# Opening of a fused attention and gated-FFN kernel: 16+2 idle products, x normalised by two engines, other banks and order

**Trace summary.** The page is one execution under the profiler, slowest core; times in us unless marked ns, Lnnn a source line. Parts: engine busy times, 40 slices in busy tenths (PEclk is TensorE's granted clock), DMA queues, the critical chain, the costliest instruction groups (busy, mean ns, idle before and its releaser), DMA issues.

```text
span 150.9 us, 5296 instructions; the slowest of 8 cores (149.1 to 150.9 us)
## 1 busy us (share of the span) xinstructions
PE 141.9 (94%) x1969; PEld 106.3 (70%) x1969; DVE 127.3 (84%) x332; ACT 121.6 (81%) x263; POOL 114.7 (76%) x159
## 2 busy tenths in 40 slices
PE   6999798899899999999999999999999999999980
PEld 2353366478768887888688868886888878984670
DVE  3688999998979897989898989898989867769673
ACT  3148889888889897999799889979997999950482
POOL 0468999999869999999899999975798983005162
PEclk9999999999999999999999999999999999999998
DMA  4899575799756860783088018702950000000002
GB/s 104 204 193 211 156 155 138 177 219 230 169 154 137 205 185 23 165 203 90 4 199 191 2 30 193 167 1 63 213 119 2 4 0 4 4 0 0 4 0 70
DMA packets 13001, 16.56 MB, mean 110 GB/s; under 512 B 1776, under 2 KB 8560, under 8 KB 12976
## 3 DMA queue, kind: packets, MB, share of 16 engines
q1 hardware_dynamic: 12688, 16.10, 46.8%
q10 hardware_dynamic: 288, 0.13, 0.3%
HBM read 5.60 MB, written 0.26 MB: 39 GB/s over the span
## 4 chain that ended last, share of the span: by engine, by line
PE 71%; ACT 12%; DVE 5%; DMA 4%; issue 3%; POOL 1%; POOLq 0%; SPq 0%; DVEq 0%; ACTq 0%
PE st_ps L742 8%; PE st_ps L744 6%; PE s_ps L714 5%; PE s_ps L847 5%; PE o_ps L778 5%; PE o_ps L774 5%; PE o_ps L775 5%; ACT p_f L985 4%; ACT p_hi L988 4%; PE s_ps L716 4%; DMA qs_all<-q_hi 4%; PE o_ps L915 4%; PE misc_ps L598 3%; PE misc_ps L614 3%; PE misc_ps L611 3%
## 5 line engine op out<-in xcount | busy, mean ns | idle before, releaser
L1374 POOL TENSOR_TENSOR p_lo<-p_f,p_hi 128x448 f16<-128x448 f32 (+1 forms) x73 | 76.2, 1066 | 9.6 <-ACT p_hi L988 9.4
L1140 DVE TENSOR_REDUCE part_max<-s_ps 128x1 f32<-128x512 f32 (+1 forms) x80 | 53.9, 684 | 1.4 <-PE s_ps L714 0.3
L985 ACT ACTIVATE p_f<-st_ps 128x448 f32<-128x448 f32 (+1 forms) x80 | 46.8, 585 | 7.9 <-PE st_ps L745 7.4
L988 ACT ACTIVATE p_hi<-st_ps 128x448 f16<-128x448 f32 (+1 forms) x80 | 47.2, 590 | 0.0
L742 PE MATMUL st_ps<-qs_all,ks_all 128*128 128x512 f16 (+7 forms) x128 | 32.9, 285 | 0.6 <-ACT p_hi L988 0.2
L775 PE MATMUL o_ps<-v_ext,p_hi 128*128 128x64 f16 x300 | 33.0, 193 | 0.0
L774 PE MATMUL o_ps<-v_ext,p_hi 128*128 128x65 f16 x300 | 32.9, 192 | 0.0
L778 PE MATMUL o_ps<-v_ext,p_lo 128*128 128x65 f16 x300 | 29.9, 194 | 0.0
L744 PE MATMUL st_ps<-qs_all,ks_all 65*128 65x448 f16 (+6 forms) x112 | 29.1, 273 | 0.0
L774 PEld LDWEIGHTS o_ps<-v_ext,p_hi 128*128 128x128 f16 x300 | 27.8, 98 | 1.7
L775 PEld LDWEIGHTS o_ps<-v_ext,p_hi 128*128 128x128 f16 x300 | 26.1, 97 | 2.3
(11 more groups left out here) (215 smaller groups left out, 318.5 us busy)
## 6 DMA issues: line engine op xcount, KB each, us to landing
ks_all<-k_hi SPq DMA_DIRECT2D x14, 256.0 KB, 3.2
qs_all<-q_hi SPq DMA_DIRECT2D x14, 192.0 KB, 3.3
ks_all<-k_lo SPq DMA_DIRECT2D x14, 128.0 KB, 3.1
qs_all<-aux_q SPq DMA_DIRECT2D x3, 384.0 KB, 5.8
qs_all<-q_hi SPq DMA_DIRECT2D x14, 64.0 KB, 2.8
qs_all<-q_lo SPq DMA_DIRECT2D x14, 64.0 KB, 2.8
ks_all<-aux_k SPq DMA_DIRECT2D x3, 256.0 KB, 7.2
x_sb<-xk SPq DMA_DIRECT2D x2, 256.0 KB, 4.2
```

Of the source, the lines that this page charges most:

```text
L985: nc.scalar.activation(p_f[:, j, 0:SLOT_WIDTH[j]], scored, ACT.Exp)
L988: nc.scalar.activation(slot_part(p_hi, h, j), scored, ACT.Exp).then_inc(exp_done, 1)
L1140: nc.vector.tensor_reduce(part_max[:, h % 2, cols], s_ps[:, n % 2, 0:len(parts) * keys].rearrange("p (i k) -> p i k", k=keys), AX_X, ALU.m ...
L1374: gp.tensor_tensor(slot_part(p_lo, h, j), p_f[:, j, 0:SLOT_WIDTH[j]], slot_part(p_hi, h, j), ALU.subtract).then_inc(lo_done["pool"], 1)
```

**Old kernel.**

- median of 3 runs: 153.76 us (152.5 to 154.85)
- the profiled execution: 152.74 us, span 150.9 us
- spans of the 8 cores: 149.1 to 150.9 us
- mean granted TensorE clock by core: 0.992 to 1.0
- PE / DVE / ACT / POOL busy in the span: 94% / 84% / 81% / 76%

**Computes.**

```python
def attn(x, wq, wk, wv, wo):            # x (4, 1024, 128), 16 heads of 64
    q, k, v = (einsum('bsd,hed->bhse', x, w) for w in (wq, wk, wv))
    scores = einsum('bhse,bhte->bhst', q, k) / 8
    scores = where(causal_mask, -1e9, scores)
    heads = einsum('bhst,bhte->bhse', softmax(scores), v)
    return concat(heads) @ wo.T

def ffn(x, w_gate, w_up, w_down):       # 8-bit integer weights / 127, hidden 384
    return (silu(x @ wg.T) * (x @ wu.T)) @ wd.T

x = x + layernorm(attn(layernorm(x)))
x = x + layernorm(ffn(layernorm(x)))
```

**Change tried.** In the opening, TensorE makes 16 idle products instead of 21, and then two more behind the moments of the first four tiles. ScalarE normalises tiles 2 and 3 of x, as x times rstd plus a bias that VectorE makes in one small operation (`x_left`); VectorE keeps tiles 0 and 1 and the second group. GpSimd makes both powers in a row, and the low part of the first key weights behind them. Chunks 2 and 3 of head 0's scores go to the banks of `st`. The three lists of the opening are written out anew; TensorE has head 0's chunks 0 to 3 ahead of `qd 1`, the queries of head 1.

```diff
--- before.py
+++ after.py
@@ -122,9 +122,10 @@
 FFN_WEIGHTS = {("st", 7, 4): 0, ("st", 9, 4): 1, ("st", 11, 4): 2}
 
 FIRST_WEIGHTS = [1, 0, 2]
+X_BY_DVE = 2
 FURTHER_FROM = {1: 3, 0: 3, 2: 4}
 
-WARM_UP = 21
+WARM_UP, WARM_LAST = 16, 2
 WARM_BETWEEN = {(0, 1): 1, (0, 2): 1, (0, 3): 1, (1, 0): 2, (1, 1): 1, (1, 2): 1, (1, 3): 1}
 KEEP_WARM = (18, 4, 0, 3)
 K_BUFS = 3
@@ -141,27 +142,30 @@
 
 
 
-START = (
-    misc_items(("x", 0, 0), ("x", 1, 0), ("kd", 0, 0), ("kd", 0, 1), ("qd", 0, 0), ("kd", 1, 0)) + [("s", 0, 0), ("s", 0, 1)]
-    + misc_items(("kd", 1, 1), ("qd", 1, 0)) + [("s", 0, 2), ("s", 0, 3)] + misc_items(("k", 1, 0)) + [("s", 0, 4)]
-    + misc_items(("k", 1, 1), ("m", 0, 0)) + [("s", 1, 0)] + misc_items(("q", 1, 0)) + [("st", 0, 0), ("s", 1, 1)]
-    + [("st", 0, 1), ("s", 1, 2)] + misc_items(("v", 0, 1)) + [("st", 0, 2), ("s", 1, 3)] + misc_items(("v", 0, 0))
-    + [("st", 0, 3), ("s", 1, 4)] + misc_items(("v", 0, 2), ("m", 1, 0)) + [("st", 0, 4)] + misc_items(("v", 0, 3))
-)
-
-SECOND_ROW = misc_items(("m", 1, 0))
-at_row, at_slot = START.index(SECOND_ROW[0]), START.index(("st", 0, 4))
-assert at_slot == at_row + 1
-START_PE = START[:at_row] + [START[at_slot]] + SECOND_ROW + START[at_slot + 1:]
-
-START_DVE = (
-    misc_items(("x", 0, 0), ("x", 1, 0), ("kd", 0, 0), ("kd", 0, 1)) + [("copy_k", 0, 0), ("copy_q", 0, 0)]
-    + [("s", 0, c) for c in range(NM)] + misc_items(("qd", 0, 0), ("m", 0, 0)) + [("s", 1, 0)]
-    + misc_items(("k", 1, 0)) + [("s", 1, 1)] + misc_items(("k", 1, 1)) + [("s", 1, 2)] + misc_items(("q", 1, 0))
-    + [("s", 1, 3), ("s", 1, 4)] + misc_items(("v", 0, 1), ("m", 1, 0), ("v", 0, 0), ("v", 0, 2), ("v", 0, 3))
-    + misc_items(("kd", 1, 0), ("kd", 1, 1), ("qd", 1, 0))
-    + [("st", 0, j) for j in range(NS)]
-)
+START = [
+    ('misc', 'x', 0, 0), ('misc', 'x', 1, 0), ('misc', 'kd', 0, 0), ('misc', 'kd', 0, 1), ('s', 0, 0),
+    ('misc', 'qd', 0, 0), ('s', 0, 1), ('misc', 'kd', 1, 0), ('misc', 'kd', 1, 1), ('misc', 'qd', 1, 0),
+    ('misc', 'k', 1, 0), ('misc', 'k', 1, 1), ('s', 0, 2), ('s', 0, 3), ('misc', 'm', 0, 0), ('s', 0, 4),
+    ('misc', 'q', 1, 0), ('st', 0, 0), ('st', 0, 1), ('s', 1, 0), ('s', 1, 1), ('misc', 'v', 0, 1), ('st', 0, 2),
+    ('misc', 'v', 0, 0), ('st', 0, 3), ('s', 1, 2), ('s', 1, 3), ('st', 0, 4), ('s', 1, 4), ('misc', 'v', 0, 2),
+    ('misc', 'm', 1, 0), ('misc', 'v', 0, 3),
+]
+START_PE = [
+    ('misc', 'x', 0, 0), ('misc', 'x', 1, 0), ('misc', 'kd', 0, 0), ('misc', 'kd', 0, 1), ('misc', 'qd', 0, 0),
+    ('misc', 'kd', 1, 0), ('misc', 'kd', 1, 1), ('s', 0, 0), ('s', 0, 1), ('s', 0, 2), ('s', 0, 3),
+    ('misc', 'qd', 1, 0), ('misc', 'k', 1, 0), ('s', 0, 4), ('misc', 'k', 1, 1), ('s', 1, 0), ('misc', 'm', 0, 0),
+    ('misc', 'q', 1, 0), ('s', 1, 1), ('st', 0, 0), ('s', 1, 2), ('st', 0, 1), ('misc', 'v', 0, 1), ('st', 0, 2),
+    ('misc', 'v', 0, 0), ('s', 1, 3), ('s', 1, 4), ('st', 0, 3), ('st', 0, 4), ('misc', 'v', 0, 2),
+    ('misc', 'm', 1, 0), ('misc', 'v', 0, 3),
+]
+START_DVE = [
+    ('misc', 'x', 0, 0), ('misc', 'x', 1, 0), ('misc', 'kd', 0, 0), ('misc', 'kd', 0, 1), ('copy_k', 0, 0),
+    ('copy_q', 0, 0), ('s', 0, 0), ('s', 0, 1), ('s', 0, 2), ('s', 0, 3), ('s', 0, 4), ('misc', 'qd', 0, 0),
+    ('misc', 'm', 0, 0), ('s', 1, 0), ('misc', 'k', 1, 0), ('s', 1, 1), ('misc', 'k', 1, 1), ('s', 1, 2),
+    ('misc', 'q', 1, 0), ('s', 1, 3), ('s', 1, 4), ('misc', 'v', 0, 1), ('misc', 'm', 1, 0), ('misc', 'v', 0, 0),
+    ('misc', 'kd', 1, 0), ('st', 0, 0), ('misc', 'kd', 1, 1), ('st', 0, 1), ('st', 0, 2), ('st', 0, 3),
+    ('misc', 'qd', 1, 0), ('misc', 'v', 0, 2), ('misc', 'v', 0, 3), ('st', 0, 4),
+]
 
 STAGED = [("kd", 1, 0), ("kd", 1, 1), ("qd", 1, 0)]
 assert sorted(START) == sorted(i for i in START_DVE if not i[0].startswith("copy"))
@@ -301,6 +305,7 @@
         oT_lo = sb("oT_lo", [P, 2, ROWS], F16)
 
         bst = sb("bst", [P, 8, 4, 9], F32)
+        x_left = sb("x_left", [P, 4 - X_BY_DVE], F32)
         mv = sb("mv", [P, 8, 4, 2], F32)
         rstd = sb("rstd", [P, 8, 4], F32)
         minus_half = sb("minus_half", [P, 4], F32)
@@ -328,6 +333,10 @@
         def misc_bank(n):
             return (misc_ps[:, 0, :], misc_ps[:, 1, :], st_ps[:, 0, :], st_ps[:, 1, :], o_ps[:, :], y_ps[:, :])[BANK[n]]
 
+        def s_bank(n):
+
+            return st_ps[:, n - 2, :] if n in (2, 3) else s_ps[:, n % 2, :]
+
         def ffn_bank(n):
             return (s_ps, st_ps)[n // 2 % 2][:, n % 2, :]
 
@@ -371,6 +380,7 @@
         w_first_hi, w_first_lo, w_scaled, w_out_scaled, w_hi_done, w_lo_done, w_out_hi, w_out_lo, f_cast, xv_made = (
             sem(n) for n in ("w_first_hi", "w_first_lo", "w_scaled", "w_out_scaled", "w_hi_done", "w_lo_done", "w_out_hi", "w_out_lo",
                              "f_cast", "xv_made"))
+        x_left_made, xn_by_act = sem("x_left_made"), sem("xn_by_act")
         stats_done, aggr_done, rstd_done = (
             [sem(f"{n}{i}") for i in range(8)] for n in ("stats_done", "aggr_done", "rstd_done"))
         eps_added = sem("eps_added")
@@ -634,7 +644,10 @@
                     if u == 0:
                         pe.wait_ge(const_in, 16)
                     for c in range(4):
-                        pe.wait_ge(xn_done, u * 4 + c + 1)
+                        if u or c < X_BY_DVE:
+                            pe.wait_ge(xn_done, u * X_BY_DVE + c + 1)
+                        else:
+                            pe.wait_ge(xn_by_act, c - X_BY_DVE + 1)
                         for _ in range(WARM_BETWEEN.get((u, c), 0)):
                             mm(s_ps[:, 0, 0:2 * P], zeros[:, 0:P], zeros[:, 0:2 * P], start=True, stop=True)
                         last = transposes(bank[:, c * P:(c + 1) * P], [xn[:, u * 4 + c, :]])
@@ -686,7 +699,11 @@
             def max_scores(h, c):
 
                 n = h * NM + c
-                if n >= 2:
+                if n in (2, 3):
+                    wait_misc_out(misc_at("kd", 0, n - 2))
+                elif n in (4, 5):
+                    pe.wait_ge(max_done, n - 3)
+                elif n >= 6:
                     pe.wait_ge(max_done, n - 1)
                 b, k, q = (h // 2) % K_BUFS, ks[(h // 2) % K_BUFS][h % 2], qs[(h // 2) % K_BUFS][h % 2]
                 if h < 2 and c in (0, FIRST_DIAGONAL):
@@ -703,7 +720,7 @@
                 for i, t0, tiles, at in MAX_BANKS[c][0]:
                     rows = slice(i * P, (i + 1) * P)
                     full = min(t0 + tiles, 2 * i) - t0
-                    o = s_ps[:, n % 2, at:at + tiles * P]
+                    o = s_bank(n)[:, at:at + tiles * P]
                     if h == 0 and c == FIRST_DIAGONAL:
                         pe.wait_ge(copies_made, 2)
                     if h == 1 and c == FIRST_DIAGONAL:
@@ -845,6 +862,9 @@
             pe.wait_ge(zeros_made, 1)
             for _ in range(WARM_UP):
                 mm(s_ps[:, 0, :], zeros[:, 0:P], zeros[:, :], start=True, stop=True)
+            pe.wait_ge(aggr_done[0], 1)
+            for _ in range(WARM_LAST):
+                mm(s_ps[:, 0, :], zeros[:, 0:P], zeros[:, :], start=True, stop=True)
 
             for item in ITEMS_PE:
                 if item[0] == "misc":
@@ -987,6 +1007,11 @@
                     act.wait_ge(pv_done, (h - 1) * BLOCKS)
                 nc.scalar.activation(slot_part(p_hi, h, j), scored, ACT.Exp).then_inc(exp_done, 1)
 
+            act.wait_ge(x_left_made, 1)
+            for c in range(X_BY_DVE, 4):
+                nc.scalar.activation(xn[:, c, :], x_sb[:, c, :], ACT.Identity,
+                                     bias=x_left[:, c - X_BY_DVE:c - X_BY_DVE + 1], scale=rstd[:, 0, c:c + 1]
+                                     ).then_inc(xn_by_act, 1)
             for item in ITEMS:
                 if item[0] == "misc":
                     misc(*item[1:])
@@ -1087,7 +1112,10 @@
                 moments(g, 4)
             for g in range(2):
                 dve.wait_ge(rstd_done[g], 1)
-                for c in range(4):
+                if g == 0:
+                    stt(out=x_left[:, :], in0=mv[:, 0, X_BY_DVE:4, 0], scalar=-1.0, in1=rstd[:, 0, X_BY_DVE:4],
+                        op0=ALU.mult, op1=ALU.mult).then_inc(x_left_made, 1)
+                for c in range(4 if g else X_BY_DVE):
                     ts(xn[:, g * 4 + c, :], x_sb[:, g * 4 + c, :], mv[:, g, c, 0:1], rstd[:, g, c:c + 1], ALU.subtract,
                        ALU.mult).then_inc(xn_done, 1)
 
@@ -1138,7 +1166,7 @@
                     dve.wait_ge(neg_max_made, h - 1)
                 keys = parts[0][2] * P
                 nc.vector.tensor_reduce(part_max[:, h % 2, cols],
-                                        s_ps[:, n % 2, 0:len(parts) * keys].rearrange("p (i k) -> p i k", k=keys),
+                                        s_bank(n)[:, 0:len(parts) * keys].rearrange("p (i k) -> p i k", k=keys),
                                         AX_X, ALU.max, negate=True).then_inc(max_done, 1)
                 if c == NM - 2 and h == 0:
```

(4 more changed lines are left out.)

**Outcome.** Run time stayed within half a per cent, up by 0.41%.

| | before | after |
|---|---|---|
| median of 20 runs each | 152.95 us | 153.4 us |
| ratio after / before, 95% interval | | 1.0041 (1.0021 to 1.0061) |
| the profiled execution | 152.74 us, span 150.9 us | 152.92 us, span 150.7 us |
| spans of the 8 cores | 149.1 to 150.9 us | 149.1 to 150.7 us |

What follows compares the result with a forecast made beforehand. A relay of normalising, turning, splitting, projecting and reducing x was taken to bound the first 27 us. 0.55 us earlier plus 0.15 from order, 0.7 in all, took 153.76 to 153.1 us, range 151.8 to 154.3.

Steps and rivals of the forecast that it cites:

- 0.55 us from x: Opening: first normalised tiles ready at 8.3 instead of 8.84 us, so the first xT_hi can start 0.55 us earlier.
- 0.15 from the order: ScalarE's short waits for TensorE near 19 and 25 us may shrink with the new order, by 0.1 to 0.2 us.
- Sharing the normalising: Opening, first four tiles of x: VectorE about 0.9 us with ScalarE some 0.6 beside it, replacing VectorE's 1.46 us.
- Both halves move together: Second four tiles start at 8.4 instead of 8.99 us; the weights' low part ends at 9.0, before the projection needs it.
- The shift should pass to the end: With TensorE busy 94% of the span, the 0.7 us saved in the opening should reach the end of the kernel.
- So the products stop being late: TensorE's opening: sixteen idle products end near 7.35 us, two more near 7.8; first normalised tile not there before 7.7.
- the banks: Head 0's first four chunks: two more banks cannot speed VectorE's back-to-back reductions (2.48 us), only let TensorE go on.
- The strongest way to slower: TensorE's clock stays low (0.43 us a product) some 5 us longer, time about 156 us; slower by over 2% given 0.03.

**Why the prediction was wrong.**

**The cause of the slower time lies outside the instructions.** The forecast summed starts and durations in the opening (0.55 us from x, 0.15 from the order) and took the shift to be the change of the time, with the time outside the span taken as unchanged. That is the step that failed. Measured on one chip, the kernel took 152.90 us on average against 152.35; of these 0.55 us, 0.44 lie outside the span: the time of a run less the span of its slowest core was 2.24 us against 1.80. It comes with ScalarE's share of the normalising, two instructions on ScalarE and a small one on VectorE. With only this share given back to VectorE it was 1.88 us and the ratio to before 1.0006; with 21 idle products instead of 18 it stayed 2.16, with the two new semaphores removed 2.23, with all the old lists 2.23, and with two more semaphores in the kernel before 1.82. The trace puts 0.35 of it into one step of the closing barrier, 451 ns instead of 102 on every core; the other 0.09 us it does not show, and 0.08 of it stayed with VectorE normalising all. Why an engine comes late there, and which, is not settled: the share lengthens both streams, and no run lengthened one alone. The kernel with the share and all the old lists had the same time outside and was still no slower than before (ratio 0.9996), as its slowest core's span was 0.36 us shorter. So the measured loss is this 0.44 us, together with a slowest core that gained nothing to set against it.

**Sharing the normalising saves nothing.** Forecast was that VectorE with 0.9 us and ScalarE with 0.6 replace 1.46 us, and the first xT_hi comes 0.55 us earlier. ScalarE needed 0.88 us for its two tiles, and started only when VectorE's small product was there, so that the last tile was ready 1.08 us behind that product's start (7.48 to 8.56 us on core 5). VectorE alone took 1.12 us for all four. The first xT_hi came 4.13 us behind the first statistics with VectorE alone, and 4.12 with ScalarE's help. The 1.46 us of before were not the price of four tiles but of four tiles with GpSimd's low part of the weights beside the first, which took 0.69 us where the others took 0.33. With the low part moved away the first took 0.34, and that is the 0.34 us that xT_hi gained where no idle product was late (4.46 before, 4.12 after). The gain came from GpSimd's new order, not from ScalarE.

**"Both halves move together" failed.** The second powers did come earlier and the second group started at 8.59 us instead of 8.99. But GpSimd's low part of the weights, put behind the powers, now runs from 8.52 to 9.19, beside that group, whose four operations took 1.45 us instead of 1.11. The forecast had it end near 9.0 and the group start at 8.4, so the two overlapped in its own figures, and it put the overlap at nothing. The contention moved from the first group to the second, and 0.34 us went back. The second half of the keys sets the first reduction, and that came 0.17 us earlier on core 5, counted from the first statistics (0.10 on cores where the idle products had not been late), not 0.55. The Trainium skill, "GPSIMD Engine Reference", 1. Specifications, says that GpSimd's SBUF interfaces are shared with VectorE, with contention for VectorE instructions in a two-port mode or with two SBUF inputs; the 1.45 against 1.11 us agree with such contention, and no run here shows the mode.

**"The shift should pass to the end" held only for cores in the middle.** The median of all core spans fell from 149.9 to 149.6 us, measured together, but the mean span of the slowest core was 150.66 us against 150.55. TensorE's new order asks for DMA copies of head 1's keys and queries earlier. Where these land late, on two of eight cores in two profiled executions, all of TensorE stood, for 1.17 and 1.41 us in one and 0.44 and 1.49 in the other, and one of the two was each time the slowest core. Late copies are not new, though: before the change the slowest core stood 0.5 us for a later one, and in nine of the eleven profiled executions of all kernels the slowest core is one that stood 0.5 to 1.5 us for some copy. How much the earlier request adds to an average run is open. With head 1's chunk 2 put back behind head 0's slot 1, the slowest core's span was 0.40 us below that of before and with all the old lists 0.36 below, but the same early chunks in the kernel before left the ratio at 0.9999. A kernel changed only off the path differed by 0.22 us in that mean, and two kernels with the same instructions by 0.30.

**The 0.15 us from the order was a loss of 0.24.** From head 0's slot 0 to head 1's first exponential it took 7.57 us before (19.76 to 27.33 on core 5) and 7.81 us after (19.55 to 27.36), also where no DMA was late. With all the old lists in the kernel after it was 7.56 or 7.57 again on all eight cores, so the new lists cost it. That used up what the front end had gained: head 1's first exponential came 22.40 us behind the first statistics after the change, on core 5, against 22.47 before on core 5 and 22.41 on core 0. Where in the rest of the span the cores in the middle gain their 0.3 us is open.

**"So the products stop being late" did not hold on every core.** On core 5 it held: they ended at 7.94 us, where 7.8 had been forecast. On cores 1 and 4 they still held up the first transpose, by 0.9 us: it started 1.41 and 1.43 us behind the start of the first tile's normalising, and 0.48 or 0.49 on five of the others. A product took 0.43 us until the granted clock rose to its higher level and 0.22 after, and with zeros alone to multiply it rose 3.7 us into the span on one core before the change and 7.1 on one after. The forecast took the count of products from one core, where it rose at 6.7.

**What held, and what was luck.** VectorE still reduces back to back, as forecast of the banks; no run changed the banks alone. The strongest way to slower, a clock that stays low, did not happen: the granted clock was 0.992 to 1.0 on all cores of the profiled execution, as before. That the forecast time of 153.1 us lies only 0.3 below the measured 153.4 is luck. It was reckoned from 153.76, a median of three runs, and 20 runs of the kernel before gave 152.95.

**What to carry to other kernels.**

Take the reported time less the slowest core's span before and after a change: it repeated within 0.2 us here, while the times scattered by over 2 us, and a change of a few instructions moved it by 0.4. When work is moved away from under one operation, look at what it lands beside. A mean over four operations can hide one that takes twice as long as the others, so look at them one by one before reckoning with a share of it. What one core shows of an opening is to be checked on the other seven. On eight cores the slowest sets the time, so a step that depends on a DMA needs slack for its latest landing, not for its median.

**What the runs showed of the hardware.**

- The time outside the span is not a constant of the chip. It was 1.75 to 1.86 us in all kernels without ScalarE's normalising and with the old front end, 1.80 to 1.94 with the new one but VectorE normalising, and 2.11 to 2.29 us in all those with ScalarE's share. The Trainium skill, "Runtime: NRT & Kernel Launch", The ~15µs preamble/postamble breakdown, has a barrier and 51 semaphores set back by each engine behind a kernel; the trace agrees, with semaphores 54 to 104, 105 to 155 and 156 to 206 each set back in a run, from 0.79 to 1.13 us behind the last instruction.
- A DMA of 128 KB issued at the same place of the program let TensorE go on at once on six cores and held it for up to 1.49 us on others. With a large load moved behind it, no core of the one profiled execution waited for it, but three waited for the next stacking, for up to 1.1 us; the kernel before had that wait as well, 0.5 us on one core and 0.4 on another.
- Four operations on 128x128 fp32 tiles took VectorE 1.45 to 1.46 us with GpSimd's `w_twice_lo` (128x256, two inputs, 0.67 us) beside the first, and 1.11 us without it. The whole difference is in the one operation that started while GpSimd's ran: 0.69 and 0.68 us for 0.34, and 0.60 where it started 0.16 us behind GpSimd's and not 0.07. In all three it ended 0.08 to 0.09 us behind GpSimd's. GpSimd's power on 128x4 elements and its 128x128 scaling, beside other tiles, cost them nothing (0.33 to 0.35 us each).
- With the same idle products from 1.17 us on, the granted clock rose to its higher level 3.7 to 7.1 us into the span, by core and execution: on one core 21 products took 6.05 us before the change, and 16 took 6.23 after.
